# Moving three guesses, the first turn and the gate by one group, splitting the gate's matmuls, and holding back loads of x behind the projections' weights

**Trace summary.** The page is one execution under the profiler, slowest core; times in us unless marked ns, Lnnn a source line. Parts: engine busy times, 40 slices in busy tenths (PEclk is TensorE's granted clock), DMA queues, the critical chain, the costliest instruction groups (busy, mean ns, idle before and its releaser), DMA issues.

```text
span 167.2 us, 4252 instructions; the slowest of 8 cores (163.2 to 167.2 us)
## 1 busy us (share of the span) xinstructions
PE 135.3 (81%) x1622; PEld 63.9 (38%) x1622; DVE 94.5 (57%) x264; ACT 123.2 (74%) x175; POOL 70.9 (42%) x167
## 2 busy tenths in 40 slices
PE   7498789988877948977579996988989889868920
PEld 7482255435323323332234341334344444323410
DVE  6556956563875652567646557565645454663350
ACT  3135668998599667899298986789979997969600
POOL 3711567674144588034254157952531542101010
PEclk9959789999999995999999999699999999999985
DMA  6797001544641301344120422224724013023000
GB/s 104 195 291 250 5 22 50 157 94 136 179 129 36 90 4 39 90 125 125 51 80 0 127 65 62 65 64 138 182 68 120 8 34 95 0 69 87 11 0 16
DMA packets 22714, 14.49 MB, mean 87 GB/s; under 512 B 1693, under 2 KB 21725, under 8 KB 22686
## 3 DMA queue, kind: packets, MB, share of 16 engines
q1 hardware_dynamic: 22398, 13.87, 29.1%
q10 hardware_dynamic: 288, 0.28, 1.1%
HBM read 8.64 MB, written 5.51 MB: 85 GB/s over the span
## 4 chain that ended last, share of the span: by engine, by line
PE 52%; DVE 20%; ACT 11%; DMA 7%; issue 5%; POOL 1%; ACTq 0%; SPq 0%; DVEq 0%; POOLq 0%
PE f_pp L2617 31%; PE f_sc L2617 12%; ACT f_e_sb L2598 8%; PE f_pp L2713 5%; DMA f_layer_s<-in_layers 4%; PE f_pp L2707 2%; DMA f_kq_res<-f_q_scr 2%; DVE f_rden L2065 2%; PE f_pp L2668 1%; DVE f_r_new L2094 1%; DVE f_firsts L2073 1%; DVE f_kq_parts L2028 1%; DVE f_kq_parts L2026 1%; DMA f_q_scr<-f_q_parts 1%; DVE f_qk L1958 1%
## 5 line engine op out<-in xcount | busy, mean ns | idle before, releaser
L2598 ACT ACTIVATE f_e_sb<-f_sc 128x1024 f32<-128x1024 f32 x112 | 106.5, 1025 | 13.1 <-PE f_sc L2617 13.0
L2617 PE MATMUL f_pp<-f_e_sb,f_v_sb 128*32 128x256 f32 (+1 forms) x896 | 61.1, 392 | 1.4 <-issue 0.9
L2617 PEld LDWEIGHTS f_pp<-f_e_sb,f_v_sb 128*32 128x32 f32 (+1 forms) x896 | 22.6, 104 | 27.9 <-issue 10.7
L2617 PE MATMUL f_sc<-f_kq_res 32*128 32x256 f16 x448 | 22.8, 277 | 7.5 <-ACT f_e_sb L2598 6.9
L2617 PEld LDWEIGHTS f_sc<-f_kq_res 32*128 32x128 f16 x448 | 7.0, 93 | 27.3 <-issue 19.1
L2449 POOL TENSOR_TENSOR f_d_new<-f_o_new,f_firsts 128x256 f32<-128x256 f32 x5 | 3.6, 727 | 27.3 <-DVE f_o_new L2073 27.3
L2065 DVE RECIPROCAL f_rden<-f_pp 128x32 f32<-128x32 f32 (+1 forms) x15 | 5.2, 344 | 15.2 <-PE f_pp L2713 15.2
L2053 DVE COPY f_o_t<-f_pp 128x512 f32<-128x512 f32 (+1 forms) x15 | 9.8, 651 | 3.7 <-PE f_pp L2617 3.4
L2713 PE MATMUL f_pp<-f_mix_s,f_o_t 128*128 128x128 f32 x56 | 9.3, 286 | 2.5 <-DVE f_q_parts L2045 0.6
L2423 POOL TENSOR_TENSOR f_qk<-f_qk,f_r_new 128x256 f32<-128x256 f32 (+1 forms) x8 | 5.6, 703 | 10.8 <-DVE f_r_new L2096 10.5
L2617 PE MATMUL f_pp<-f_w_all,f_xt 128*128 128x512 f32 x16 | 9.0, 644 | 1.3 <-DVE f_r_new L2096 0.9
(11 more groups left out here) (190 smaller groups left out, 201.2 us busy)
## 6 DMA issues: line engine op xcount, KB each, us to landing
f_kq_res<-f_q_scr SPq DMA_DIRECT2D x12, 256.0 KB, 3.2
f_q_scr<-f_q_parts SPq DMA_DIRECT2D x16, 128.0 KB, 1.9
f_q_scr<-f_kq_parts SPq DMA_DIRECT2D x12, 128.0 KB, 2.0
f_k_scr<-f_kq_parts SPq DMA_DIRECT2D x6, 256.0 KB, 2.5
f_kq_res<-f_k_scr SPq DMA_DIRECT2D x4, 256.0 KB, 3.4
f_row_s<-in_rows SPq DMA_DIRECT2D x1, 608.0 KB
f_xt<-in_x_t SPq DMA_DIRECT2D x1, 384.0 KB, 8.3
f_x_sb<-in_x_rows SPq DMA_DIRECT2D x1, 384.0 KB, 8.7
```

Of the source, the lines that this page charges most:

```text
L2598: act.activation(e_sb[:, n % EUNITS, :].rearrange("p (a x) -> p a x", a=UNIT), sc[:, ring(UNIT * n):ring(UNIT * n) + UNIT, :], ACT.Exp, sc ...
L2617: return pe.matmul(out_, l, r, start=start, stop=stop)
```

**Old kernel.**

| | us |
|---|---|
| time, median of 3 runs (168.56 to 169.03) | 169.02 |
| the profiled execution's own time | 169.26 |
| its span on the slowest core (core 3; the others 163.2 to 167.1) | 167.2 |
| TensorE (PE) busy | 135.3 |
| ScalarE (ACT) busy | 123.2 |
| of it the 112 exponentials of the scores | 106.5 |
| VectorE (DVE) busy | 94.5 |
| GpSimd (POOL) busy | 70.9 |

**Computes.**

```python
x = L0_attn_x                       # (8, 256, 128)
xn = _layernorm(x, axis=-1)
s = _L0_attn_ref(xn, Wq, bq, Wk, Wv, bv, Wo, bo, ...)
g = _silu(_L0_ffn_ref(xn, m1, m2, mb, w1, w2, b2))
x = x + s * g
# attention, for i in 0, 1, 2 (heads of 8 elements):
qp = qcur @ lq_w.T + lq_b ; kp = k_full @ lk_w.T + lk_b ; vp = v_full @ lv_w.T + lv_b
sq = _ln(qp, lnc_w) * rsqrt(temp) ; sk = _ln(kp, lnd_w)
probs = softmax(einsum(sq, sk) * inv_sqrt_e, masked to the window)
iter_out = einsum(probs, vp)
diff = mean(abs(iter_out - prev))   # decides on window and convergence
qcur = qcur + iter_out
# feed-forward: argmax(lr @ m2 + mb) picks w1 and w2, relu between, + b2
```

**Modification.** Five things change. The guesses of the key-and-query sets 4, 5 and 6 and of the update (1,1) stand one group later in ScalarE's stream. The task ("t", 0), the turn of the first step's outputs, goes from behind the outputs in loop group 7 to ahead of them in group 8, and the squaring and summing of the update (1,0) moves one group later with it. The four matmuls of "rs" (the gate's second layer) are split: two in the new task "rh" at group 46, two in "rs" at 47. VectorE's function gated, which has a reciprocal of 128x256, is written at group 50 and no more at 49, and so behind the queries of update (1,6). SyncE waits, after the mixes and the first part of x, until the weights have landed, and only then issues the other loads.

```diff
--- before.py
+++ after.py
@@ -129,14 +129,14 @@
 ENOUGH = 1.0 + 1e-4
 
 
-EARLY = {2: [("p", 7)], 3: [("pick", 1)], 4: [("kq", 2)], 7: [("kq", 3)], 12: [("t", 1)], 13: [("p", 9)], 16: [("q", (1, 1))], 17: [("p", 10)],
+EARLY = {2: [("p", 7)], 3: [("pick", 1)], 4: [("kq", 2)], 7: [("kq", 3)], 8: [("t", 0)], 12: [("t", 1)], 13: [("p", 9)], 16: [("q", (1, 1))], 17: [("p", 10)],
          20: [("t", 3)], 21: [("p", 11)], 24: [("t", 4)], 25: [("p", 12)], 28: [("t", 5)], 29: [("p", 13)],
          32: [("q", (2, 0))], 33: [("lg", 1)], 36: [("t", 7)], 37: [("q", (1, 3))], 40: [("q", (1, 4))], 41: [("h", 0)],
          46: [("q", (1, 5))], 47: [("rs", 0)], 50: [("q", (1, 6))], 51: [("s", 0)]}
-LATE = {5: [("pick", 2)], 6: [("b", 0)], 7: [("t", 0)], 10: [("p", 8)], 11: [("q", (1, 0))], 14: [("t", 2)], 18: [("kq", 4)],
+LATE = {5: [("pick", 2)], 6: [("b", 0)], 10: [("p", 8)], 11: [("q", (1, 0))], 14: [("t", 2)], 18: [("kq", 4)],
         22: [("q", (1, 2))], 23: [("x", 0)], 26: [("kq", 5)], 27: [("lr", 0)], 30: [("t", 6)], 31: [("lg", 0)],
         34: [("kq", 6)], 35: [("f", 0)], 38: [("t", 8)], 39: [("m", 0)], 42: [("t", 9)], 43: [("m", 1)], 44: [("t", 10)],
-        45: [("h", 1)], 48: [("a", 0)], 49: [("t", 11)], 52: [("t", 12)], 53: [("y", 0)],
+        45: [("h", 1)], 46: [("rh", 0)], 48: [("a", 0)], 49: [("t", 11)], 52: [("t", 12)], 53: [("y", 0)],
         56: [("t", 13)], 58: [("t", 14)]}
 TASKS = {i: EARLY.get(i, []) + LATE.get(i, []) for i in sorted({*EARLY, *LATE})}
 SLOT = {task: i for i, tasks in TASKS.items() for task in tasks}
@@ -151,8 +151,8 @@
 
 
 SQUARED, SUMMED, GUESSED, REFINED, WEIGHED = range(5)
-LEADS = {("kq", 3): (4, 3, 2, 2, 1), ("kq", 4): (5, 4, 4, 3, 2), ("kq", 5): (5, 4, 4, 3, 2), ("kq", 6): (5, 4, 4, 3, 2),
-         ("q", (1, 0)): (4, 3, 1, 1, 1), ("q", (1, 1)): (4, 3, 3, 2, 1)}
+LEADS = {("kq", 3): (4, 3, 2, 2, 1), ("kq", 4): (5, 4, 3, 3, 2), ("kq", 5): (5, 4, 3, 3, 2), ("kq", 6): (5, 4, 3, 3, 2),
+         ("q", (1, 0)): (3, 2, 1, 1, 1), ("q", (1, 1)): (4, 3, 2, 2, 1)}
 PREMISES = 44
 
 PICKED = [(0, 1), (0, 0), (0, 3), (1, 1), (2, 1)]
@@ -174,6 +174,9 @@
 def window(i):
 
     return max([s for s in range(NS) if FIRST[s] + LAG <= i], default=0) if i < NG + LAG else NS
+
+
+assert window(SLOT["rh", 0]) == window(SLOT["rs", 0])
 
 
 class Steps:
@@ -1762,6 +1765,8 @@
             sp.dma_start(mix_s[:, 0:4, :], mixes[:, 0:4, :]).then_inc(mixes_in[0], 16)
             tokens_in(0)
             sp.dma_start(mix_s[:, 4:5, :], mixes[:, 4:5, :]).then_inc(mixes_in[1], 16)
+
+            sp.wait_ge(weights_in, 16)
             tokens_in(1)
             columns_in(0)
             tokens_in(2)
@@ -2197,7 +2202,7 @@
                     queries_out(i)
                 elif kind == "t":
                     tokens(i)
-                else:
+                elif kind != "rh":
                     own_task(task)
 
             for u in range(2):
@@ -2265,7 +2270,7 @@
                     own_variances()
                 if 0 <= i - PREMISES < 5:
                     premises(i - PREMISES)
-                if i == SLOT["s", 0] - 2:
+                if i == SLOT["s", 0] - 1:
                     gated()
                 for s in range(NS - 2):
                     if i == SLOT["t", s] + 2 and (STEPS[s] == (0, 0) or STEPS[s][0] == 1):
@@ -2685,7 +2690,7 @@
                 bank = bank_of(task)
                 slot = SLOT[task]
                 before = [t for t in ORDER if SLOT[t] <= slot and ORDER.index(t) < ORDER.index(task)
-                          and window(SLOT[t]) == window(slot)]
+                          and window(SLOT[t]) == window(slot) and t[0] != "rh"]
                 if before:
 
                     pe.wait_ge(*used(before[-1]))
@@ -2742,9 +2747,10 @@
                     pe.wait_ge(own_used, OWN_OF["f", 0] + 1)
                     for f in range(2):
                         last = mm(bank[:, f * T:(f + 1) * T], hit_s[:, :], hot_t[:, 2 * i + f, :])
-                if kind == "rs":
+                if kind in ("rh", "rs"):
+
                     pe.wait_ge(own_used, OWN_OF["h", 1] + 1)
-                    for f in range(FT):
+                    for f in range(0, FT // 2) if kind == "rh" else range(FT // 2, FT):
                         last = mm(bank[:, 0:T], w2_s[:, f * D:(f + 1) * D], hh[:, f, :], start=f == 0, stop=f == FT - 1)
                 if kind == "a":
                     pe.wait_ge(mine_biased, 1)
```

**Outcome.** The edit saved 2.9% of the run time.

The kernel after the change takes 164.0 us (median of four executions, 163.41 to 174.16) against 168.85 us before (four executions beside it). The ratio is 0.9706, with a 95% interval of 0.9661 to 0.9752, so the change saves 5.0 us (4.2 to 5.7).

A forecast was written before the change was run, and what follows sets the result against it. ScalarE's 106.5 us of exponentials paces the loop, chains of single steps both ends. Terms 1.7 + 3.0 + 0.5 + 1.0 - 0.5 = 5.7 us of 169.0, taken as 4.8 us: 164.2 us, range 161.8 to 167.2.

The forecast's parts named there:

- the term of the guesses: Loop: ScalarE stands 6.2 us in three guesses waiting for VectorE's variances; one group later, about half is gained, 3.0 us.
- the gate: End: with the gate's reciprocal behind the queries of update (1,6), 1.8 us leave the chain; counted as 1.7 us.
- the turn: Loop: the first turn behind the scores of group 8 should shorten ScalarE's longest score wait of 1.8 us; 0.5 us.
- the weights: Start: weights take 6.10 us from issue to landing, on the chain; with later loads held back, 1.0 us less.
- a late x: Start: held-back parts of x, first needed at about 10.6 us, should land just then; may take 0.5 us back.
- gains that do not add up: Whole kernel: an engine set free meets the next wait, so the 5.7 us sum was taken as 4.8 us.
- The danger that the forecast named: Guesses one group from refining on GpSimd hold up TensorE's turns; with late x, about 170.5 us; chance of slower 0.07.
- It spoke of the clock only at the start: Start: folding at half clock in the third slice; 1.71 us of eight matmuls would halve if clock kept; nothing counted.
- The start: Start: the chain runs through the weights; 1.0 us less from holding later loads, 0.5 us back for x.

**Why the prediction was right, and where its steps were off.**

The forecast was 164.2 us with a range of 161.8 to 167.2 us; the kernel took 164.0 us. That it came so near is in part luck: the term of the guesses was a little small, those of the gate, the turn and the weights were too large, a cost put down for a late x was not paid, and 0.9 us had been taken off for gains that do not add up. Beside the time, the text below gives the mean span: from the first to the last instruction of a core, the mean over all eight cores and the executions that are compared.

**The main cause** is the later place of the guesses (a logarithm and an exponential each) of the three key-and-query sets in ScalarE's program. With these three moved and nothing else, the kernel took 0.9809 of the time before (0.9736 to 0.9882), 3.2 us less, and the mean span of the cores fell by 3.6 us; the whole change gave 5.0 us (4.2 to 5.7) and a mean span 4.1 us lower. With all of the change but the guesses the kernel took 0.9963 (0.9914 to 1.0012) of the time before. The forecast for them was 3.0 us, half of the 6.2 us in which ScalarE waited for the variances. That was right in size, and the mechanism, an in-order engine that stands in front of a logarithm while exponentials are ready or soon ready behind it, is what the traces show: the waits for variances fell from 6.2 us to 0, those for scores grew by about half of that (12.6 to 15.7 us, means of 32 cores each), and TensorE's waits for exponentials fell from 6.9 to 1.0 us on the slowest cores. The danger that the forecast named, TensorE held up as the guesses now come so shortly before their refining on GpSimd, is there but small: TensorE's waits for queries from GpSimd rose from 0.4 to 1.4 us.

**What the forecast had not seen in it** is TensorE's clock. It spoke of the clock only at the start. In the loop of the kernel before TensorE ran at half clock for 6.8 to 17.1 us a core, around the three stalls; after, for 0 to 6.9 us. Over 32 cores with the guesses in place, and over 32 with them moved, the loops are longer by 0.28 us for each us at half clock. By that slope about 1.5 of the 3.3 us that the loop lost came with the clock and 1.8 us with the waits; no run changed the clock alone, so this split is an estimate. The Trainium skill, in TensorE: Matmul & The Clock Gate, Part 1, says that a gate sets TensorE's clock by how busy the engine has lately been, and that this gate lets through either all of the clock or half of it. This case agrees: the granted clock of a short stretch in these profiles is 1.00 or 0.50 or a mix of them, that is 2.4 or 1.2 GHz, and 16 matmuls of the outputs take 1.06 us at the one and 1.91 us at the other.

**The gate** was forecast at 1.7 us, because VectorE's work on the gate, above all its reciprocal, held up the queries of the last update by 1.9 us. This step was mis-sized: the queries were indeed taken 1.8 us sooner, but with the gate alone moved the stretch from the queries to the end fell from 16.6 to 16.9 us to 15.9 to 16.1 us, and the mean span by 0.7 us. (The time of that kernel, 0.9895 of before with an interval of 0.9817 to 0.9974, would allow both sizes.) The forecast followed one consumer of VectorE's work, the queries, and took the whole delay as gain. Three things stood close behind. The last step's scores hung on these queries only narrowly: TensorE stood 0.45 us for them on the slowest core, and on two of the eight cores no such wait shows. The store of the queries, issued 1.8 us sooner, took longer: from its issue to that of the load behind it 2.3 to 2.4 us on all 32 cores with the gate ahead of the queries, 3.1 to 3.9 us on all 32 with the gate behind them. And the reciprocal of 1.75 us now stands in front of the product with the gate, for which TensorE waits 0.83 us before its next outputs. ScalarE shows what is left of it: it has ten exponentials of 0.96 us each, 9.6 us, between its own part of the gate (142.39 us) and the first exponential of the last step (153.82 us), where 11.4 us were spent. So 1.8 us was the most that waits could give; 0.7 us of it was given, and 1.1 us of waits are left (10.8 us after the change), 0.88 us of them behind the product with the gate.

**The turn** of the first step's outputs, moved behind the scores of group 8, was forecast at 0.5 us. Nothing of it shows: with the guesses moved the loop takes 115.2 to 117.3 us with the turn where it was and 115.3 to 117.5 us with it moved. It was not run by itself. What the kernel with all but the guesses gained, 1.1 us of mean span, is the gate's 0.7 us, the hold's 0.2 us and 0.2 us for the turn and the split matmuls together. The wait of ScalarE of 1.8 us that it was to shorten did go (the longest there is now 0.65 us on the slowest core), yet the loop is no shorter for it.

**The start** was forecast at 1.0 us less for the weights, as SyncE holds back the loads behind them, and 0.5 us more because parts of x are among the loads held back. The first was too large. On the slowest cores of the two traces the weights landed 1.1 us sooner (6.1 and 5.0 us after their issue), but over eight profiles it is 4.8 us with the hold and 5.2 us without, and the first exponential came 0.65 us sooner (22.6 against 23.2 us, means of 24 and 40 cores). Part of that goes with TensorE's clock, for which the forecast counted nothing: the folding of the weights ran partly at half clock, 4.5 to 5.1 us in place of 3.7 to 3.9 us, on 2 of 24 cores with the hold and on 10 of 40 without. The late x cost next to nothing: of the 24 cores with the hold one shows TensorE waiting for it, 0.33 us, and a load of it that took 6.5 us to land took 3.2 us. How much of the start reached the end is not clear of the scatter. With nothing but this hold the kernel took 0.9948 (0.9901 to 0.9994) of the time before, and its mean span fell by 0.2 us; the whole change with it took 0.9706 and without it 0.9692 of the time, no difference that shows, and again 0.2 us of the mean span. In the profile of the kernel before the cores that began the loop 3 us late (25.5 and 25.7 us) needed 118.1 and 119.1 us for it and two early ones (22.6 us) 122.2 and 122.1 us, as if the loop gave a late start back. That does not hold: the earliest core of the same profile, at 22.0 us, needed 119.4 us, and over the 32 cores with the guesses in place start and length of the loop are unrelated (correlation -0.07). What goes with the length is the time at half clock, 6.8 us on the late cores and 17.1 us on those two.

**Off in one more way**: the trace that the forecast was read from is that of the slowest core, whose start was the latest of all eight, 25.7 us, and whose loop was the second shortest. Read on the slowest core of each trace the start looked 3.2 us better after the change, the loop only 1.8 us (119.1 against 117.4 us); over eight cores it is 1.2 and 4.0 us.

**What to carry to other kernels.**

When an engine works in order, a small instruction that waits for another engine costs all that stands behind it; place it where its input is surely there, and do not count the whole wait as gain, as other waits close up behind it (here about half was gained). Before counting a delay in front of one consumer in full, look at what the moved work delays instead, and add up the busy time of the pacing engine over the same stretch: the difference is the most that can be won, and can be more than twice what is won (1.8 and 0.7 us here). On eight cores read a stretch on all of them, for the slowest core is slow by chance as well as by cause.

**What the runs showed of the hardware.**

- A stall of ScalarE can cost twice. TensorE, with less to do while it lasts, fell to half clock in or behind it: before a fall the trace shows it busy for 1.65 and 2.05 of 4.00 us. By the scatter between cores half clock then cost 0.28 us of the loop for each us that it lasted (an estimate), and not the 0.5 us that an engine setting the pace would lose; ScalarE's exponentials take 1.02 us on average in the kernel before and after alike.
- The same program is at half clock for different times on different cores: on the eight cores of one execution of the kernel before it was 6.8 to 17.1 us of the loop, and the loops scatter from 118.1 to 122.2 us. With the stalls gone they scatter from 115.3 to 117.5 us.
- In the start, over 64 cores of eight profiles, the pause of TensorE ahead of the folding of the weights was 1.85 to 3.0 us on 12 cores, and there the folding took 4.5 to 5.1 us with the clock at half for part of it; on the other 52 the pause was 0.46 to 1.61 us and it took 3.7 to 3.9 us. On these 12 cores the first exponential comes at 23.6 to 25.7 us, on the others at 21.5 to 24.0 us.
- The same store of the last update's queries takes 2.3 to 2.4 us from its issue to that of the load that waits for it when it is issued 2.8 us behind the queries (32 cores), and 3.1 to 3.9 us when it is issued 0.9 us behind them (32 cores). Why was not tried.
